# A three-layer block kernel with its prologue, epilogue and output stage written out

## The edit

The loops are kept for the middle iterations only. The start (blocks 0 to 5) and the end (iterations from 27, on VectorE, ScalarE and GpSimd from about there) are straight lists of the same stages on every engine, interleaved in another order; the waits that the body's order made needless or needed are written beside the calls. The first weight load is cut in two, with the columns of `aq_T`, `ak_T` and `omega_T` first, and the weight preparation is cut into functions that are called one by one.

In the output stage the 16 groups become 18 units (two of two tiles, fourteen of four, two of two). Six PSUM banks are used instead of four. The tanh is written back into its PSUM bank, and VectorE alone adds it to all tiles of the unit. GpSimd makes the negated mean and the bias of the scaling. VectorE scales one tile of ten of the units and ScalarE the rest: 10 and 54 tiles, where it was 16 and 48. Unit 0 adds the state part directly, without the split into high and low parts.

```diff
+UNITS = [(0, 2), (2, 2)] + [(t, GT) for t in range(GT, TILES - GT, GT)] + [(TILES - 4, 2), (TILES - 2, 2)]
+ON_DVE = [0, 1] + [n % 2 for n in range(len(UNITS) - 4)] + [1, 1]
...
-            sp.dma_start(wts[:, 0:FRONT_COLS], weights[:, 0:FRONT_COLS]).then_inc(front_in, 16)
+                sp.dma_start(wts[:, 0:OMEGA_COLS], weights[:, 0:OMEGA_COLS]).then_inc(omega_in, 16)
...
-            for i in range(6):
-                body(i)
-            with pe.Fori(6, 27, 4) as i:
-                for n in range(4):
+            omega_product1()
+            omega_product0()
+            value_product1()
+            value_product0()
+            project_z0(0)
+            project_vqk0(0)
+            project_vqk1(0)
+            project_z1(0)
+            pe.wait_ge(bias1_v, 1)
+            turn_features0(0)
+            project_vqk0(1)
...
+            with pe.Fori(6, 25, 3) as i:
+                for n in range(3):
                     body(i + n)
-            for i in range(30, NB + 5):
-                body(i)
+            step1_cand(22)
+            step1_gates(22)
+            retention_output(23)
...
+            turn_x2(31)
+            step3_cand(30)
+            step3_gates(30)
+            gates_of_x_lo(31)
+            gates_of_x(31)
+            step0_cand(31)
+            step0_gates(31)
+            step1_cand(31)
+            step1_gates(31)
+            tokens1()
+            step2_cand(31)
+            step2_gates(31)
+            tokens0()
...
+            state_direct()
+            state_sum()
...
-                act.activation(e_h[:, n % 2, :], OUT_Z[n][:], ACT.Tanh).then_inc(f_tanh, 1)
+                act.activation(OUT_Z[n % 6][:, 0:k], OUT_Z[n % 6][:, 0:k], ACT.Tanh).then_inc(f_tanh, 1)
...
-                dve.tensor_tensor(group(x2_all, g, 0, GT - 1), group(x2_all, g, 0, GT - 1),
-                                  e_h[:, odd, 0:(GT - 1) * D], ALU.add).then_inc(f_s, 1)
+                dve.tensor_tensor(x2_all[:, r], x2_all[:, r], OUT_Z[n % 6][:, 0:k * D], ALU.add).then_inc(f_s, 1)
...
-                dve.scalar_tensor_tensor(e_nb[:, n, :], e_mv[:, n, :, 0], -1.0, e_rs[:, n, :],
-                                         ALU.mult, ALU.mult).then_inc(f_nb, 1)
...
-                pool.tensor_tensor(group(x2_all, g, GT - 1, GT), group(x2_all, g, GT - 1, GT),
-                                   e_h[:, odd, (GT - 1) * D:GT * D], ALU.add).then_inc(f_sp, 1)
...
+                pool.tensor_tensor(e_ve[:, r], e_mv[:, r, 1], ln_eps[:, 1, 0:k], ALU.add).then_inc(f_ve, 1)
+                pool.tensor_tensor(e_nm[:, r], zeros[:, 0:k], e_mv[:, r, 0], ALU.subtract)
+                pool.wait_ge(f_ve, n + 1)
+                pool.tensor_tensor(e_rs[:, r], e_ve[:, r], minus_half[:, 0:k], ALU.pow).then_inc(f_rs, 1)
+                pool.wait_ge(f_rs, n + 1)
+                pool.tensor_tensor(e_nb[:, r], e_nm[:, r], e_rs[:, r], ALU.mult).then_inc(f_nb, 1)
```

More of the change, by code:

```diff
@@ L253, in program @@
[L253 to L263, removed]
+        OUT_Z = bank[3:8] + [bank[2]]
@@ L326, in _ @@
-            for i in range(1, 4):
-                body(i)
-            with sp.Fori(4, NB) as i:
-                body(i)
-            for i in range(NB, NB + 3):
-                body(i)
[L333 to L341, removed]
+                load_x_attn(i - 2)
@@ new lines, in body @@
+                load_ctx(i - 3)
+                load_x_mlp(i - 2)
+                load_xT(i)
+            load_omega()
+            load_xT(0)
+            load_front()
+            load_consts()
+            load_weights()
+            load_xT(1)
+            load_x_attn(0)
+            load_x_mlp(0)
+            load_xT(2)
+            load_x_attn(1)
+            load_ctx(0)
+            load_x_mlp(1)
+            load_xT(3)
+            with sp.Fori(4, 25) as i:
+                body(i)
+            load_ctx(22)
@@ new lines, in _, with store @@
+            load_ctx(27)
+            load_x_attn(28)
+            load_xT(30)
+            load_x_mlp(28)
+            load_xT(31)
+            load_x_attn(29)
+            load_ctx(28)
+            load_x_mlp(29)
+            load_ctx(29)
+            load_x_attn(30)
+            load_x_attn(31)
+            load_x_mlp(30)
+            load_ctx(30)
+            load_x_mlp(31)
+            load_ctx(31)
+            def store(n):
+                t0, k = UNITS[n]
+                if ON_DVE[n]:
+                    sp.wait_ge(f_o, sum(1 for m in ON_DVE[:n + 1] if m))
+                sp.wait_ge(f_oa, n + 1)
+                at = t0 % GT * D
+                sp.dma_start(out[t0 // GT, :, at:at + k * D], x2_all[:, t0 * D:(t0 + k) * D]).then_inc(stored[n % 2], 16)
@@ L342, in _ @@
+            for n in range(len(UNITS)):
+                store(n)
             for odd in range(2):
-                sp.wait_ge(stored[odd], 16 * (NG // 2))
+                sp.wait_ge(stored[odd], 16 * len(UNITS[odd::2]))
         @block.tensor
         def _(pe):
[L349 to L355, removed]
@@ L501, in project_vqk0 @@
             def project_vqk0(b):
+                if first(b):
+                    pe.wait_ge(value_lo_v, 1)
                 pe.wait_ge(xlo_p, b + 1)
@@ L1054, in scale @@
-            def scale(g, n):
-                for t in range(GV, GT):
-                    ins = act.activation(group(x2_all, g, t, t + 1), group(x2_all, g, t, t + 1), ACT.Identity,
-                                         bias=e_nb[:, n, t:t + 1], scale=e_rs[:, n, t:t + 1])
-                ins.then_inc(f_oa, 1)
-            for g in range(4):
-                last(g, g, g >= 3)
-            with act.Fori(4, NG - 3, 4) as g:
-                for n in range(4):
-                    last(g + n, n, True)
@@ L1065, in _ @@
-            for g in range(NG - 3, NG):
-                act.wait_ge(f_nb, g + 1)
-                scale(g, g % 4)
+                tanh_in1(i - 6)
+                tanh_forget1(i - 6)
+                keep_keys(i - 4)
+                keep_rv(i - 4)
+                relu01(i - 3)
+                tanh_cand2(i - 6)
+                tanh_in2(i - 6)
+                tanh_forget2(i - 6)
+                x1_high(i - 4)
+                keep_x1T(i - 4)
+                keep_values0(i - 1)
+                squares0(i - 1)
@@ new lines, in _ @@
+            rq_high()
+            relu01(0)
+            squares0(2)
+            keep_values0(2)
+            relu23(0)
+            rk_high()
+            gate_w_high()
+            ctx_high(0)
+            squares1(2)
+            keep_values1(2)
+            features0_q(2)
+            x_high(3)
+            features0_k(2)
+            features1_q(2)
+            features1_k(2)
+            n_high(1)
+            keep_features0(2)
+            keep_features1(2)
+            keep_keys(0)
+            keep_rv(0)
@@ new lines, in _ @@
+            relu01(1)
+            keep_x1T(0)
+            x1_high(0)
+            keep_values0(3)
+            squares0(3)
+            ctx_high(1)
+            relu23(1)
+            keep_values1(3)
+            features0_q(3)
+            squares1(3)
+            x_high(4)
+            features0_k(3)
+            features1_q(3)
+            features1_k(3)
+            n_high(2)
+            keep_features0(3)
+            keep_features1(3)
+            keep_keys(1)
+            keep_rv(1)
+            relu01(2)
@@ new lines, in _ @@
+            keep_values0(4)
+            x1_high(1)
+            keep_x1T(1)
+            squares0(4)
+            relu23(2)
+            x2_high(0)
+            keep_x2T(0)
+            squares1(4)
+            features0_q(4)
+            keep_values1(4)
+            features0_k(4)
+            keep_features0(4)
+            tanh_in0(0)
+            features1_q(4)
+            tanh_forget0(0)
+            tanh_cand0(0)
+            features1_k(4)
+            ctx_high(2)
+            n_high(3)
@@ new lines, in _ @@
+            keep_features1(4)
+            tanh_cand1(0)
+            tanh_in1(0)
+            x_high(5)
+            tanh_forget1(0)
+            keep_rv(2)
+            keep_keys(2)
+            relu01(3)
+            tanh_cand2(0)
+            tanh_in2(0)
+            tanh_forget2(0)
+            squares0(5)
+            x1_high(2)
+            keep_x1T(2)
+            relu23(3)
+            keep_values0(5)
+            keep_x2T(1)
+            ctx_high(3)
+            tanh_in3(0)
+            x2_high(1)
@@ new lines, in _ @@
+            tanh_forget3(0)
+            tanh_cand3(0)
+            keep_values1(5)
+            features0_q(5)
+            squares1(5)
+            x_high(6)
+            features0_k(5)
+            tanh_cand0(1)
+            tanh_in0(1)
+            tanh_forget0(1)
+            features1_q(5)
+            features1_k(5)
+            n_high(4)
+            keep_features0(5)
+            keep_features1(5)
+            tanh_cand1(1)
+            with act.Fori(7, 26, 3) as i:
+                for n in range(3):
+                    body(i + n)
@@ new lines, in _ @@
+            tanh_in2(27)
```

(387 more changed lines are left out.)

1989 lines of the change are left out of this document (1450 added, 539 removed).

## What the kernel has to compute

```python
# layer 1: linear attention with softmax features (2 heads, 128 features), then an MLP
def _phi(x, omega):
    z = x @ omega.T - 0.5 * sum(x * x); z = z - max(z)
    return exp(z) / sqrt(m) + FEAT_EPS
attn = causal_linear_attention(phi(q), phi(k), v) @ Wo
h = _layernorm(batch + attn, gamma, beta)
x = _layernorm(x + (maximum(h @ W1 + b1, 0.0) @ W2 + b2))
# layer 2: retention; queries from x, keys and values from ctx_1024
scores = einsum('bld,bmd->blm', xpos(x @ Wq), xpos(ctx @ Wk)) * decay_mask
x = _layernorm(x + scores @ (ctx @ Wv))
# layer 3: a recurrence over all 128 sequences, then an output of all tokens
def step(c, xt):
    ft = sigmoid(xt @ wf.T + c @ uf.T + bf)
    it = sigmoid(xt @ wi.T + c @ ui.T + bi)
    gt = tanh(xt @ wc.T + c @ uc.T + bc)
    return ft * c + it * gt
h = tanh(x @ wo.T + c_final @ uo.T + bo)
out = _layernorm(x + h)
```

## Baseline

| what | value |
|---|---|
| time, median of 3 runs | 569.39 us (568.70 to 570.42) |
| profiled execution: its time, its span | 570.55 us, 568.8 us |
| PE busy | 527.0 us (93%) |
| DVE busy | 459.7 us (81%) |
| ACT busy | 442.3 us (78%) |
| POOL busy | 326.5 us (57%) |
| chain that ended last, by engine | PE 85%, DVE 4%, ACT 4%, POOL 4%, issue 2% |

### Its profile

How to read it: one execution, slowest core, us unless ns; L and a number is a source line. 1 busy time by engine, 2 the same in 40 slices (tenths; PEclk the granted TensorE clock), 3 DMA queues, 4 the chain that set the end, 5 groups by cost and what they waited for, 6 DMA issues and landing times.

```text
span 568.8 us, 13397 instructions
## 1 busy us (share of the span) xinstructions
PE 527.0 (93%) x4056; PEld 495.9 (87%) x4056; DVE 459.7 (81%) x1866; ACT 442.3 (78%) x1387; POOL 326.5 (57%) x568
## 2 busy tenths in 40 slices
PE   5699999999999999999999999999999999877860
PEld 4488999999999999999999999999999999767650
DVE  2568888888888888888888888888888888643796
ACT  3577888888888888888888888888888887732486
POOL 1236666656656566565556656665666656630685
PEclk9899999999999999999999999999999999977995
DMA  5102110111111111111111111001111100000133
GB/s 185 37 21 65 39 39 26 25 38 37 37 37 37 37 37 37 37 37 37 37 37 31 33 37 36 21 26 37 37 37 37 39 30 20 11 0 1 37 129 131
DMA packets 21196, 23.40 MB, mean 41 GB/s; under 512 B 2353, under 2 KB 18738, under 8 KB 21042
## 3 DMA queue, kind: packets, MB, share of 16 engines
q1 hardware_dynamic: 21170, 23.08, 13.4%
HBM read 18.88 MB, written 4.19 MB: 41 GB/s over the span
## 4 chain that ended last, share of the span: by engine, by line
PE 85%; DVE 4%; ACT 4%; POOL 4%; issue 2%; DMA 1%; POOLq 0%; DVEq 0%; ACTq 0%
PE gate_banks L367 14%; PE bank L361 8%; PE bank L362 8%; PE bank L363 8%; PE bank L615 5%; PE bank L573 4%; PE gate_banks L593 4%; PE banks L484 3%; PE banks L441 3%; PE bank L410 3%; PE bank L417 3%; PE banks L433 3%; PE banks L492 3%; PE bank L634 2%; PE banks L452 2%; PE bank L372 2%
## 5 line engine op out<-in xcount | busy, mean ns | idle before, releaser
L367 PE MATMUL gate_banks<-state,gate_u 128*128 128x64 f32 x768 | 103.0, 271 | 2.9 <-DVE state L1179 2.1
L367 PEld LDWEIGHTS gate_banks<-state,gate_u 128*128 128x128 f32 x768 | 98.4, 195 | 4.4 <-DVE state L1179 2.6
L1596 POOL TENSOR_TENSOR x_lo<-x1T,x_hi 128x256 fp32r<-128x256 f32 x32 | 23.5, 734 | 45.3 <-ACT x1T L825 45.3
L1139 DVE TENSOR_SCALAR x<-bank,mv,rstd 128x128 f32<-128x128 f32 x128 | 43.6, 401 | 2.0 <-POOL rstd L1585 2.0
L361 PE MATMUL bank<-sw_hi,x_lo 128*128 128x512 f32 x96 | 41.2, 429 | 1.6 <-issue 1.6
L1608 POOL TENSOR_TENSOR x_lo<-x2T_all,x_hi 128x256 fp32r<-128x256 f32 x32 | 23.5, 733 | 31.8 <-ACT x_hi L851 31.8
L1646 POOL TENSOR_TENSOR x_mlp_b<-x_mlp,wts 128x256 f32<-128x256 f32 x32 | 20.3, 634 | 35.5 <-DVE bank L1359 35.5
L361 PE MATMUL bank<-n_hi,sw_lo 128*128 128x256 f32 x128 | 38.7, 302 | 0.2 <-ACT hidden L799 0.2
L362 PE MATMUL bank<-sw_lo,x_hi 128*128 128x512 f32 x96 | 38.4, 400 | 0.0
L363 PE MATMUL bank<-sw_hi,x_hi 128*128 128x512 f32 x96 | 38.2, 398 | 0.0
L912 ACT ACTIVATE cand<-gate_banks,gate_b 128x64 f32<-128x64 f32 x32 | 10.0, 314 | 34.6 <-PE gate_banks L367 34.6
(11 more groups left out here) (197 smaller groups left out, 1957.4 us busy)
## 6 DMA issues: line engine op xcount, KB each, us to landing
xT<-x_cols SPq DMA_DIRECT2D x32, 128.0 KB, 2.1
x_attn<-x_rows SPq DMA_DIRECT2D x32, 128.0 KB, 2.1
x_mlp<-x_rows SPq DMA_DIRECT2D x32, 128.0 KB, 2.1
ctxT<-ctx_cols SPq DMA_DIRECT2D x32, 128.0 KB, 2.1
out<-x_all SPq DMA_DIRECT2D x16, 256.0 KB, 2.0
wts<-weights SPq DMA_DIRECT2D x1, 1285.0 KB, 7.9
wts<-weights SPq DMA_DIRECT2D x1, 448.0 KB, 3.6
con<-consts SPq DMA_DIRECT2D x1, 320.0 KB, 5.2
```

The lines of the kernel that those rows point to most:

```text
L367: return pe.matmul(gate(g, k), gate_u[:, g, :], state[:], start=False, stop=True, skip_group_check=True)
L1139: ins = dve.tensor_scalar(dst[:, t, :], src[t] if isinstance(src, list) else src[:, t, :], mv[n][:, t, 0:1], rstd[n][:, t:t + 1], ALU.subt ...
L1596: pool.tensor_tensor(x1_lo[:], x1T[:], x1_hi[:].bitcast(F32), ALU.subtract).then_inc(x1lo_p, 1)
```

## Expected

The prediction took the kernel as TensorE-bound in the middle (100 to 450 us), with gains only at the two ends and in the output stage: 569.4 - 5 - 4 - 3 = 557.4 us, predicted as 557, range 548 to 565.

## On the chip

Run time went down by 1.5%.

The changed kernel takes 563.82 us (median of 4 runs, 561.68 to 564.56), beside 569.9 us for the kernel before; the ratio is 0.985, with a 95% interval of 0.9806 to 0.9894. It is faster by some 6 us, half of what was forecast, and within the stated range. The profiled execution took 564.56 us, with a span of 562.8 us.

A forecast was written before the change was run, and what follows sets the result against it.

The forecast's parts named there:

- Start (prologue): First and third ten microseconds: loading omega weights first, delaying later weight preparation and interleaving blocks 0 to 5 saves about 5 us.
- The split of the first weight load: At the start: omega weights loaded alone first, one of the reasons for winning half of 9.6 us of PE idle time.
- Epilogue: Last four blocks: the recurrence itself stays, but packing other work around it saves about 1 us each, 4 us.
- Output stage: Residual to VectorE, small operations to GpSimd, more scaling on ScalarE, smaller units at both ends: together 3 us saved.
- gain for each group of four tiles: Output stage: GpSimd swaps its 672 ns residual for two operations of some 0.2 us; a group falls 0.2 to 0.3 us.
- "about 1 us" for filling and draining: Output stage: smaller units at both ends shorten filling and draining by about 1 us.
- GpSimd as what paced a group: Output stage: GpSimd's power (1033 ns) and residual (672 ns) make up most of the roughly 2.1 us between groups.
- The forecast's way to a slower kernel: Output stage: ScalarE and VectorE become slower than GpSimd by 0.4 us a group, ends gain 3 us: 573 us; slower 0.05.

## Looking back

### Why the forecast sum was twice the gain

The main cause of the 6 us is the output stage: put into the kernel before by itself it gave 562.42 us against 570.76, and its trace is 7.1 us shorter from the last state of the recurrence to the end. The new start adds 2.5 us at a like clock (4.0 between the two traces), and 4 to 5 us of the two together are lost again to a TensorE clock that stays at half speed through the last block's recurrence: with that clock brought back by added work the kernel takes 4.3 us less. The forecast added 5, 4 and 3 us; the traces have 4.0, a loss of 3.3, and 5.4. That the time still lies in the stated range is in part luck: a gain that became a loss and a gain that was too small in the forecast offset each other.

- **Start (prologue), forecast 5 us as half of TensorE's idle time: the right cause, too large.** The gate matmuls of block 2, a mark for the end of the start, come at 86.27 us instead of 90.24. But 1.4 of these 4.0 us are a fall of the granted clock between 16 and 20 us in the traced run of the kernel before; another run with the same old start, without that fall, reached the mark at 88.80. TensorE's idle time in the first and the third ten microseconds fell by 3.0 us, not by 5. The split of the first weight load, one of the forecast's reasons, gave nothing: with one load TensorE starts 1.1 us later and the gates of block 2 come at 86.29 us. What counts is the new order, which leaves TensorE less idle in the first 30 us.
- **Epilogue, forecast "about 1 us on each of the last four blocks", 4 us saved: the step that failed.** It cost about 3 us. Packing won nothing: from the gates of the fourth last block to those of the last it took 34.4 us in both kernels. From there to the last state it took 14.0 us instead of 11.1. The forecast counted what packing would save and took the granted clock as given. But the change also swapped the four-tile token products of the output, which stood between the last serial steps, for two-tile ones, and one position lost its products altogether. TensorE then had gaps, the clock stayed at 1.2 GHz to 527 us, where before it was back at 2.4 GHz from 518, and the six products of each of the last three steps took 1.54 us instead of 0.8 to 0.9. With useless products added behind the first two steps of that block, and nothing else touched, the clock came back before 515 us, this stretch took 11.3 us, and the kernel took 559.54 us instead of 563.82. With the four-tile products moved back between the steps it took 557.78 us, near the forecast sum though from other terms. The Trainium skill, TensorE: Matmul & The Clock Gate, Part 1, says that the clock is set by how busy the engine has lately been; the added work that made the kernel faster agrees.
- **Output stage, forecast 3 us: too small.** From the last state to the end it fell by 5.4 us, and by 7.1 with the output stage alone, where the products stood as before; with the useless products added it took 36.8 us instead of 44.6. The forecast's gain for each group of four tiles, 0.2 to 0.3 us, was nearly right: they start 1.86 us apart instead of 2.18, which gives 3.2 us over ten of them. The term that was too small is "about 1 us" for filling and draining: outside these ten units 2.2 us were won, and 3.9 with the output stage alone. The forecast named GpSimd as what paced a group, and that is half of what the spacing fell by: with GpSimd's residual moved to VectorE alone, groups came 2.02 us apart, and VectorE was then busy all the time. The other 0.16 us came with the rest of the change: the bias moved to GpSimd and six of VectorE's 16 scaled tiles to ScalarE, along with two-tile units, more banks and other waits. These parts were not run apart, neither for the spacing nor for the filling. ScalarE, busy 10.00 of 10 us, sets the pace now.
- **The forecast's way to a slower kernel, ScalarE and VectorE overloaded:** half right. Both are full (10.00 and 9.90 of 10 us), at a pace that is still 0.3 us better than before for each group of four tiles.
- **Tanh written back into PSUM:** no gain. With the tanh in SBUF VectorE's residual takes 681 ns instead of 675, and the runs at a like clock took 564.0 and 564.3 us, where the changed kernel's took 563.6 to 564.6. The Trainium skill, VectorE: DVE Perf Modes, section Why PSUM operands drop a tier, says that a PSUM operand holds float32 work at the basic rate; an add of two float32 tensors from SBUF was no quicker here (681 ns), so nothing was given up by reading PSUM.

### What to carry to other kernels

Where a serial chain of small matmuls ends a kernel, look at the granted clock of that stretch first: work that fills TensorE's gaps there can be worth more than the time that it takes, and moving such work away can cost more than it saves. Before a residual or a scaling is moved off one engine, add up the next busiest: here GpSimd, VectorE and ScalarE stood at 8.5, 9.4 and 7.9 of 10 us, and freeing the first alone gave half of the gain in spacing between groups (0.16 of 0.32 us). Where a stage has only some 16 groups, its filling and draining can be worth as much as its pace (3.9 of 7.1 us here). Idle time at the start can be worth reordering even where the first load is not what holds it up; before two traces are compared there, look whether the clock was the same.

### What the runs showed of the hardware

Sixteen useless fp32 matmul instructions between serial steps shortened the kernel by 4.3 us, as they brought the granted clock from 0.50 to 1.00 some 13 us earlier (514 instead of 527 us). A busy TensorE is no sign of the higher clock by itself: from 518 to 526 us the changed kernel's TensorE shows 2.00 of every 2 us busy at 0.50, and the 1.00 comes only behind that. A fall of the clock need not come in every execution of the same stage: with the old start the clock of 10 to 20 us was 0.83 in two traces and 1.00 in a third, and the gates of block 2 came 1.4 to 1.7 us later with the fall. The power of GpSimd took 1006 ns for 128x4 values and 697 ns for 128x2, so the two-tile units do not halve it.
